# Two graph layers on one core: tables rounded in halves, clears moved, list loads reordered, four units of look-ups ahead

### What is the reference?

```python
# layer 0: h1..h4 are typed projections of x, w5e a typed projection of the edge features
num = jnp.sum(h3[edge_dst] * (h4[edge_src] + w5e), axis=-1)
score = jax.nn.softmax((num / jnp.sqrt(HEAD_DIM))[:, None], axis=-1)[:, 0]
msg = score[:, None] * (h2[edge_src] + w5e)
out = h1 + jax.ops.segment_sum(msg, edge_dst, num_segments=n)
# layer 1: messages relu(x[src] + edge_feats @ We + be) + EPS, softmax over each node's edges
zmax = jax.ops.segment_max(z, dst, num_segments=n)
ez = jnp.exp(z - zmax[dst])
agg = jax.ops.segment_sum(m * (ez / denom[dst]), dst, num_segments=n)
out = (node_feats + agg) @ Wm + bm
```

### What was edited?

The first rounding of the tables and what follows from it are done in two halves, with separate counts of `s_rounded` and `s_left`. The clears of `h3d`, `run` and `merge` move ahead of the bounds loop; the small index work for the middle node moves behind the first two selections. The first four list loads move ahead of the weight loads, the fifth ahead of the wait for the zero fill. `PICK_LEAD` goes from 3 to 4, and the pieces in the loop from 6.9 to 6.5 tiles. TensorE waits for the weights after the look-ups ahead instead of before them.

```diff
@@ -66,7 +66,8 @@
 FEATS1 = 4
 ROUND = float(2 ** 23)
 MIDDLE = N_NODES // 2
-PICK_LEAD = 3
+KHALVES = (slice(0, KT), slice(KT, NT))
+PICK_LEAD = 4
 PICK_RING = 6
 PICKED = sorted([*range(0, CHUNKS, 2), 13, 25, 37, 49, 61, 73, 85])
 PICKS = len(PICKED)
@@ -74,7 +75,7 @@
 PIECES = [(u * NT + a, u * NT + b) for u in range(PICK_LEAD) for a, b in ((0, KT), (KT, NT))]
 AHEAD_PIECES = len(PIECES)
 while PIECES[-1][1] < UNITS * NT:
-    PIECES.append((PIECES[-1][1], min(UNITS * NT, PICK_LEAD * NT + round(6.9 * (len(PIECES) - AHEAD_PIECES + 1)))))
+    PIECES.append((PIECES[-1][1], min(UNITS * NT, PICK_LEAD * NT + round(6.5 * (len(PIECES) - AHEAD_PIECES + 1)))))
 
 
 def gnn_program(nc, t, out):
@@ -432,6 +433,9 @@
             sp.wait_ge(s_sel, NT)
             for a, b in ((0, WHOLE), (WHOLE, NP)):
                 sp.dma_start(of_node[a:b], H[a:b, :, C:3 * C]).then_inc(s_h24, 16)
+            sp.wait_ge(s_slots, 48)
+            for u in range(SLOTS):
+                sp.dma_start(slots_of_unit(u), rows_of_unit(u)).then_inc(slots_in[u], 16)
             sp.wait_ge(s_wzero, 2)
             for h in range(2):
                 b = h * C
@@ -443,9 +447,6 @@
             sp.dma_start(wm[C:C + 1, :], t["bm"]).then_inc(s_weights, 16)
             for z in range(ZEROS_EARLY, ZEROS_NEXT):
                 sp.dma_start(flat[z], zeros[:, :]).then_inc(s_injzero, 16)
-            sp.wait_ge(s_slots, 48)
-            for u in range(SLOTS):
-                sp.dma_start(slots_of_unit(u), rows_of_unit(u)).then_inc(slots_in[u], 16)
             for z in range(ZEROS_NEXT, ZEROS):
                 sp.dma_start(flat[z], zeros[:, :]).then_inc(s_injzero, 16)
 
@@ -477,12 +478,13 @@
                 load_features0(c, 0, halves(c))
                 load_keep(c, 0, halves(c))
 
-            sp.wait_ge(s_injzero, 16 * ZEROS)
-            sp.dma_start(idx[:, RING:CHUNKS, :], all_idx[:, RING:CHUNKS, :]).then_inc(s_idx[1], 16)
-
             def load_pick(u):
                 sp.wait_ge(hot_ready[0], last_piece(u - SLOTS) + 1)
                 sp.dma_start(slots_of_unit(u), rows_of_unit(u)).then_inc(slots_in[u % SLOTS], 16)
+
+            load_pick(SLOTS)
+            sp.wait_ge(s_injzero, 16 * ZEROS)
+            sp.dma_start(idx[:, RING:CHUNKS, :], all_idx[:, RING:CHUNKS, :]).then_inc(s_idx[1], 16)
 
             sp.wait_ge(s_fix_row, 1)
             sp.wait_ge(s_inj, 16 * NT)
@@ -494,7 +496,7 @@
 
             for c in range(2, CHUNKS):
                 s, r = c % 2, c // 2
-                for u in range(SLOTS, UNITS):
+                for u in range(SLOTS + 1, UNITS):
                     if c == max(2, first_piece(u) - AHEAD_PIECES - 3):
                         load_pick(u)
                 load_features0(s, r, halves(c))
@@ -667,10 +669,11 @@
                 act.activation(H[:, i, :].rearrange("p (q c) -> p q c", q=4)[:, 0::3, :],
                                bank[(NT + i) % 4][0:NP, 0:2 * C].rearrange("p (q c) -> p q c", q=2), ACT.Copy).then_inc(s_sel, 1)
             act.wait_ge(s_sel, 2 * NT)
-            act.activation(by_table(table0[0]), H_by_table, ACT.Copy).then_inc(s_rounded, 1)
-
-            act.wait_ge(s_left, 1)
-            act.activation(table0[1], left0, ACT.Copy).then_inc(s_rounded, 1)
+            for at in KHALVES:
+                act.activation(by_table(table0[0][:, at, :]), H_by_table[:, at, :, :], ACT.Copy).then_inc(s_rounded, 1)
+            for half, at in enumerate(KHALVES):
+                act.wait_ge(s_left, half + 1)
+                act.activation(table0[1][:, at, :], left0[:, at, :], ACT.Copy).then_inc(s_rounded, 1)
 
             def exponents(s, r, c):
                 act.wait_ge(diff_ready[s], r + 1)
@@ -748,7 +751,7 @@
 
             act.wait_ge(s_x1, GROUPS)
             act.activation(table[0][:, 0:NT, :], x1, ACT.Copy).then_inc(s_rounded, 1)
-            act.wait_ge(s_left, 3)
+            act.wait_ge(s_left, 5)
             act.activation(table[1][:, 0:NT, :], across, ACT.Copy).then_inc(s_rounded, 1)
 
             def messages(s, r, c):
@@ -844,8 +847,6 @@
             for i in range(NT):
                 ins = pe.matmul(bank[0][0:1, 0:C], mid_mask[:, i:i + 1], H[:, i, 3 * C:4 * C], start=(i == 0), stop=(i == NT - 1))
             ins.then_inc(s_h3, 1)
-            pe.wait_ge(s_weights, 16 * 10)
-            pe.wait_ge(s_mb_i, 1)
 
             def add_rows(s, c, which):
 
@@ -928,9 +929,12 @@
                                     start=True, stop=True)
                 ins.then_inc(runT[s], 1)
 
-            pe.wait_ge(s_left, 2)
             for p in range(AHEAD_PIECES):
+                if p < 2:
+                    pe.wait_ge(s_left, 3 + p)
                 pick0(p)
+            pe.wait_ge(s_weights, 16 * 10)
+            pe.wait_ge(s_mb_i, 1)
             for c in range(-1, CHUNKS - 2):
                 if AHEAD_PIECES + c + 1 < len(PIECES):
                     pick0(AHEAD_PIECES + c + 1)
@@ -982,7 +986,7 @@
                                         is_transpose=True, start=True, stop=True)
                     ins.then_inc(runT[s], 1)
 
-            pe.wait_ge(s_left, 4)
+            pe.wait_ge(s_left, 6)
             for half in range(2):
                 pick(0, half)
             for c in range(-2, CHUNKS + 1):
@@ -1115,6 +1119,15 @@
             then(dve.tensor_copy(shift[:, 1:NP], ident[0:NP, 0:NP - 1]))
             then(dve.tensor_copy(slot_of[:, :], slot_i[:, :]))
 
+            for s in range(2):
+                dve.memset(h3d[s][:, :], 0.0)
+                then(dve.memset(run[s][:, :], 0.0))
+            then(dve.memset(merge[:, :, :], 0.0))
+            for h in range(2):
+                for b in range(SPLIT):
+                    at = slice(b * C, (b + 1) * C)
+                    then(dve.tensor_copy(merge[at, h, h * C:(h + 1) * C], ident[at, at]))
+
             for i in range(NT):
                 dve.wait_ge(s_got[group_of(i)], 16 * size(group_of(i)))
                 ins = dve.tensor_scalar(le[i % 4][:, 0:ROW], found[:, i, :], node[:, i:i + 1], 0.0, ALU.is_le, ALU.add,
@@ -1141,30 +1154,25 @@
             then(dve.scalar_tensor_tensor(in_row[:, :], node[:, :], float(DUMP), in_row[:, :], ALU.add, ALU.mult))
             then(dve.tensor_tensor(tmp_n[:, :], tmp_n[:, :], in_row[:, :], ALU.add))
             dve.tensor_copy(first_i[0:NP, :], tmp_n[:, :]).then_inc(s_first_i, 1)
-            dve.wait_ge(s_h3, 1)
-            dve.tensor_copy(fix[0:1, :], bank[0][0:1, 0:C]).then_inc(s_fix_row, 1)
-            dve.wait_ge(s_mbps, 1)
-            dve.tensor_scalar(cross_i[:, :], bank[2][:, 0:1], 2.0, 1.0, ALU.mult, ALU.add)
-            dve.tensor_tensor(mb_i[:, :], bank[2][0:C, 0:1], lane[:, :], ALU.add).then_inc(s_mb_i, 1)
-            then(dve.tensor_tensor(last_row[:, :], last_row[:, :], has_edges[:, :], ALU.mult))
-            then(dve.tensor_scalar(last_i[0:NP, :], last_row[:, :], float(EP), None, ALU.add))
-            then(dve.tensor_tensor(last_row[:, :], last_row[:, :], not_cross[:, :], ALU.mult))
-            dve.tensor_scalar(last1_i[0:NP, :], last_row[:, :], float(EP), None, ALU.add).then_inc(s_last_i, 1)
-
-
-            for s in range(2):
-                dve.memset(h3d[s][:, :], 0.0)
-                then(dve.memset(run[s][:, :], 0.0))
-            then(dve.memset(merge[:, :, :], 0.0))
-            for h in range(2):
-                for b in range(SPLIT):
-                    at = slice(b * C, (b + 1) * C)
-                    then(dve.tensor_copy(merge[at, h, h * C:(h + 1) * C], ident[at, at]))
-
-            dve.wait_ge(s_rounded, 1)
-            dve.tensor_tensor(by_table(left0), H_by_table, by_table(table0[0]), ALU.subtract).then_inc(s_left, 1)
-            dve.wait_ge(s_rounded, 2)
-            dve.tensor_tensor(table0[2], left0, table0[1], ALU.subtract).then_inc(s_left, 1)
+
+
+
+            def left_over(half):
+
+                at = KHALVES[half]
+                dve.wait_ge(s_rounded, 1 + half)
+                dve.tensor_tensor(by_table(left0[:, at, :]), H_by_table[:, at, :, :], by_table(table0[0][:, at, :]),
+                                  ALU.subtract).then_inc(s_left, 1)
+
+            def lowest(half):
+
+                at = KHALVES[half]
+                dve.wait_ge(s_rounded, 3 + half)
+                dve.tensor_tensor(table0[2][:, at, :], left0[:, at, :], table0[1][:, at, :], ALU.subtract).then_inc(s_left, 1)
+
+            left_over(0)
+            left_over(1)
+            lowest(0)
 
             def one_hot0(p):
 
@@ -1235,7 +1243,19 @@
                 dve.tensor_tensor_scan(run[s][:, :], keep_late[s][:, :], p_prob[:, :], run[1 - s][:, CH - 1:CH],
                                        ALU.mult, ALU.add).then_inc(run_ready[s], 1)
 
-            for p in range(AHEAD_PIECES + 1):
+            one_hot0(0)
+            lowest(1)
+            one_hot0(1)
+            dve.wait_ge(s_h3, 1)
+            dve.tensor_copy(fix[0:1, :], bank[0][0:1, 0:C]).then_inc(s_fix_row, 1)
+            dve.wait_ge(s_mbps, 1)
```

(11 more changed lines are left out.)

### What does the profiler show before the change?

One profiled execution on the slowest core, in us unless ns is written; L12 is line 12 of the kernel. 1 busy time (PEld: TensorE's weight loads), 2 busy tenths in 40 slices (PEclk: granted clock), 3 DMA queues, 4 the chain that ended last, 5 costly groups with the idle time before them and its releaser, 6 DMA issues.

```text
span 1811.9 us, 28657 instructions
## 1 busy us (share of the span) xinstructions
PE 1627.9 (90%) x8720; PEld 1029.6 (57%) x8720; DVE 1629.2 (90%) x3313; ACT 784.8 (43%) x1508; POOL 1319.1 (73%) x1377
## 2 busy tenths in 40 slices
PE   6598999999999999999860799999999999999946
PEld 6545666666666666666550355555555555555535
DVE  6645999999999999999877599999999999999985
ACT  4202333333333333333331366666666666666651
POOL 6777777777777777777755677777777777777744
PEclk9799999999999999999975899999999999999965
DMA  9975565656666666566652266666666666666641
GB/s 312 373 205 149 169 185 170 183 171 183 173 180 171 183 175 179 175 178 173 183 151 67 65 185 187 186 187 184 184 184 185 185 186 185 185 185 185 179 138 49
DMA packets 216628, 322.18 MB, mean 178 GB/s; under 512 B 62017, under 2 KB 124026, under 8 KB 216347
## 3 DMA queue, kind: packets, MB, share of 16 engines
q1 hardware_dynamic: 128556, 147.55, 27.2%
q0 software_dynamic: 44016, 70.01, 18.6%
q10 hardware_dynamic: 43904, 102.79, 15.1%
HBM read 186.93 MB, written 133.22 MB: 177 GB/s over the span
## 4 chain that ended last, share of the span: by engine, by line
POOL 42%; PE 38%; issue 14%; DMA 2%; DVE 2%; ACT 1%; SPq 0%; ACTq 0%; DVEq 0%; POOLq 0%
POOL rows L609 31%; PE wide L872 20%; POOL block L599 5%; PE wide L881 4%; PE wide L854 4%; PE bank L927 2%; PE bank L909 2%; PE bank L918 2%; PE bank L894 2%; POOL block L585 2%; POOL rows L599 1%; POOL d_inj L619 1%; POOL typed L629 1%; PE wide L859 1%; DMA feat<-in_ea16x3T 1%
## 5 line engine op out<-in xcount | busy, mean ns | idle before, releaser
L609 POOL DMA_INDIRECT rows<-d_x,idx x588 | 557.4, 948 | 186.3 <-issue 178.8
L599 POOL DMA_INDIRECT block<-d_h,idx x496 | 480.9, 970 | 151.1 <-issue 150.5
L970 PE MATMUL wide<-late,ntype_i 125*128 125x512 bf16 x975 | 220.9, 382 | 49.7 <-DVE ntype_i L1318 49.7
L872 PE MATMUL wide<-late,typed 125*128 125x512 bf16 x728 | 219.5, 383 | 18.8 <-DVE late L1178 18.8
L970 PE MATMUL wide<-edge_lists,ntype_i 125*128 125x512 bf16 x936 | 209.9, 379 | 0.0
L599 POOL DMA_INDIRECT rows<-d_h,idx x176 | 169.1, 961 | 53.6 <-issue 53.6
L690 ACT ACTIVATE keep_late<-keep 128x512 bf16<-128x512 bf16 x98 | 61.8, 630 | 332.2 <-DVE run L1235 332.2
L872 PE MATMUL wide<-edge_lists,typed 125*128 125x512 bf16 x672 | 199.9, 379 | 0.7 <-DVE late L1178 0.7
L970 PEld LDWEIGHTS wide<-late,ntype_i 125*128 125x128 bf16 x975 | 96.2, 99 | 156.2 <-DVE ntype_i L1318 50.1
L981 PE MATMUL wide<-ident,block 128*128 128x128 f32 x784 | 142.5, 307 | 37.9 <-DVE block L1358 29.3
L776 ACT ACTIVATE bank<-prob_wide 128x512 f32<-128x512 f32 x98 | 59.0, 602 | 211.7 <-DVE block L1358 208.9
(11 more groups left out here) (227 smaller groups left out, 3328.8 us busy)
## 6 DMA issues: line engine op xcount, KB each, us to landing
d_run<-block ACTq DMA_DIRECT2D x98, 512.0 KB
d_inj<-zeros SPq DMA_DIRECT2D x28, 896.0 KB, 15.0
inj<-d_inj SPq DMA_DIRECT2D x98, 256.0 KB
d_run<-stage ACTq DMA_DIRECT2D x98, 256.0 KB
feat<-in_ea16x3T SPq DMA_DIRECT2D x196, 96.0 KB
types<-d_type SPq DMA_DIRECT2D x196, 64.0 KB
keep<-d_keep SPq DMA_DIRECT2D x196, 64.0 KB
keep<-d_pen SPq DMA_DIRECT2D x196, 64.0 KB
```

The costliest lines, as they stand in the source:

```text
L599: pool.indirect_dma_start(out=ring[c % RING][:, j, h, :], out_offset=None, in_=d_h24, in_offset=bass.IndirectOffsetOnAxis(ap=idx[:, c, at: ...
L609: pool.indirect_dma_start(out=rows1[c % RING1][:, j, h, :], out_offset=None, in_=d_x1, in_offset=bass.IndirectOffsetOnAxis(ap=idx[:, c, at ...
L872: ins = pe.matmul(p_pick[s][:, 0:cols], table0[n][:, k, :], hot0[b][:, k - b * KT, 0:cols], start=(k == 0 and n == 0), stop=(k == NT - 1 a ...
L970: ins = pe.matmul(p_hot[s], table[q][:, SPLIT * k:SPLIT * (k + 1), :].rearrange("p b c -> p (b c)"), hot[s][:, k, :], start=(k == 0 and q ...
```

### How fast was the old version?

| what | us |
|---|---|
| time, median of 3 runs (lowest, highest) | 1813.62 (1812.79, 1814.25) |
| the profiled execution's own time | 1813.69 |
| its span | 1811.9 |
| PE / DVE / POOL busy in the span | 1627.9 / 1629.2 / 1319.1 |
| PE / DVE / ACT / POOL busy, 240 to 700 us | 460.0 / 444.1 / 164.0 / 349.1 |
| subtractions L1165 and L1167 on DVE: start, length | 73.27, 3.49 and 79.70, 3.49 |
| gathers on POOL beside them: start, length | 73.53, 4.05 and 80.38, 3.62 |
| a gather elsewhere: length, and the gap to the next | 0.94, 0.30 |
| 21 look-up matmuls in the loop; one turn of the loop | 4.53; 8.28 |
| store of `d_h24` issued; ten weight loads; four list loads issued | 38.7; 44.5 to 50.8; 54.0 to 60.2 |
| DMA share, 44-48, 48-51, 51-54, 54-57 us | 1.01, 0.56, 0.89, 1.01 |
| first `inj` loads issued | 145.3 |
| last gather of the first layer starts | 938.0 |
| last store of the first layer starts | 957.2 |

### Did it help?

The kernel needs nearly the same time, 0.32% more.

| what | before | after |
|---|---|---|
| median of 11 runs, us | 1813.82 | 1819.03 |
| lowest, highest, us | 1811.96, 1815.55 | 1817.18, 1824.69 |
| profiled execution's own time; its span, us | 1813.69; 1811.9 | 1819.61; 1817.8 |
| PE / DVE / POOL busy in the span, us | 1627.9 / 1629.2 / 1319.1 | 1636.4 / 1627.5 / 1321.9 |
| first scatter into `d_inj` starts, us | 110.66 | 110.12 |

The ratio is 1.0032, with a 95% interval of 1.0022 to 1.0041: 5.2 us slower.

What follows compares the result with a forecast made beforehand. GpSimd's gather stream was taken to bound the first layer, so faster TensorE work gained 0; 1813.6 us plus 1 for a later scatter minus 0.5 for small overlaps gave 1814.0 us, range 1810.0 to 1819.0.

Steps and rivals of the forecast that it cites:

- In the first layer GpSimd sets the pace: First layer: GpSimd's 672 row gathers, 854.7 us with gaps, set its end; a faster TensorE only waits longer.
- The step that failed: First layer's loop: smaller pieces save TensorE some 0.26 of 8.28 us per chunk, 23 us over the layer; the end gains 0.
- the two gathers that the subtractions before the loop stretched: Before the loop: whole-table subtractions stretched two gathers to 4.05 and 3.62 us instead of 0.94, 5.8 us in all.
- The prologue: Before the loop: look-ups start at 74 instead of 87.28 us; the fourth unit adds 16.2 us, ending near 145 us.
- The start of the scatter: Before the loop: GpSimd's scatter, at 110.66 us before the change, starts about 1 us later behind a later zero fill.
- The gain beside the subtractions: Before the loop: halved subtractions may cost GpSimd's gathers 2 us less, but this turns into a wait for the zero fill.
- The strongest way to a slower kernel: Zero fill delayed the full 6 us, or GpSimd waits for ring buffers at chunks 8 and 9: 1818.5 us; slower had 0.18.

### Why was the prediction wrong?

I forecast no change, 1814.0 us within 1810.0 to 1819.0. It came out at 1819.03 us, 0.32% slower, just outside the range, and 0.18 was all I gave to slower.

The main cause: with look-up pieces of 6.5 instead of 6.9 tiles VectorE's mask of the edge features, an operation of 0.75 us once a turn, comes round in a rhythm in which it more often runs at the moment at which it holds off a GpSimd gather. Such a gather takes mostly 1.29 us instead of 0.94. Gathers over 1.15 us rose from 21 to 39, and GpSimd's stream of gathers, which sets the end of the first layer, ended 5.6 us later. With 6.9 tiles put back alone the kernel took 1815.3 us; with the mask turned into a product of 0.42 us it took 1804.7 us and no gather of the loop was over 1.15 us; with the same 6.5 tiles a turn in another order it took 1816.6 us.

Point by point:

- "In the first layer GpSimd sets the pace": right, and the best-founded part. TensorE's wait for gathered rows rose from 6.5 to 19.7 us, and making the stream end 14.0 us sooner, with the shorter product in place of the mask, took 14.3 us out of the time.
- The step that failed: the smaller pieces were to save 0.26 us of 8.28 us per chunk, all ahead of a GpSimd that does not get faster, so that the end gains 0. The shorter turn was there (8.00 us after, 8.22 before, mean of 40 turns), and it gave nothing, but GpSimd got slower: its gathers in the loop took 608.3 us instead of 602.5. I had priced the two gathers that the subtractions before the loop stretched, but put the same effect at nothing inside the loop, as if an engine that waits for no semaphore of another were independent of it. The page told otherwise: its gathers had means of 970 and 961 ns where an undisturbed one takes 0.94 us. Of this the two long gathers of the prologue explain 5.8 us, or 12 ns of the 970; nearly all of the rest, 9.2 us in the loop, was already time under the mask, and I did not ask what it was or whether the change would move it.
- The prologue: right in its parts. Look-ups were put at 74 us and began at 74.40. The start of the scatter was put 1 us later and came 0.5 us sooner. The gain beside the subtractions turned into a wait for the zero fill, of 2.17 us, as forecast. With the halves, the moved clears and the sooner list loads, but three units ahead and pieces of 6.9 tiles as before, the kernel took 1813.7 us, unchanged.
- The strongest way to a slower kernel, a late zero fill or GpSimd waiting for ring buffers at chunks 8 and 9, put at 1818.5 us, had nearly the right time and the wrong reasons. The zero fill was not late, and GpSimd entered chunk 8 0.2 us ahead of before. A wait for the ring at chunk 9 did turn up, of 2.58 us, but in a run with pieces of 6.7 tiles; none is in the trace of the changed kernel.

How the rhythm locks is a reading of the trace, not tested apart from it. A gather and its gap take 1.25 us. Turns of 6, 7, 7 and 6 tiles put the masks 7.84, 8.11, 8.20 and 7.85 us apart: 32.0 us for four. In that time GpSimd does 25 gathers, 31.2 us, and two that are stretched by 0.35 and one by 0.09 us fill it to 32.0. So the stretching itself makes the pattern return to the same phase, and pairs of long gathers come every 32.0 us from 167.78 to 559.68 us. Then one turn takes 8.36 us and the pattern shifts; why was not found, and TensorE's first wait for rows comes only at 671 us. The phases say the same: 35 of the 96 masks of the loop after the change start 0.9 to 1.0 us behind the start of a gather, just where they stretch the next one by a third of a microsecond, against 16 before. In the kernel before about half of the masks started together with a gather (28 within 0.06 us) or some 0.7 us behind its start (20), where they stretch it by nothing and the next one by 0.1 us at most. It had 21 stretched gathers, where evenly spread phases would give some 27, an estimate from the window of 0.34 us in which the traces show more than 1.15 us, in a step of 1.25 us, for 98 turns.

The Trainium skill has this in "SBUF — State Buffer", section "Who interferes with whom": a VectorE instruction with two SBUF inputs contends with a GpSimd instruction that reads SBUF, since its second input comes through the read port that the two share. The traces agree as far as the mask and the subtractions go: the gather reads its index list from SBUF and ended 0.81 to 0.83 us past the end of the mask in 276 of 278 cases. They do not show that the second input is what matters, because a product with one SBUF input held the gather in the same way in 35 of 35 cases; nor do they show which port it is. What they do set apart are operations with an input in PSUM, which held none. The same section of the Trainium skill infers that a `tensor_tensor` does not stall DMAs issued by GpSimd; there the measurements differ, with a gather of 4.05 us beside a subtraction of 3.49 us.

What stays open: with four units ahead and 6.9 tiles the kernel took 1815.3 us, with three units 1813.7 us, with 25 and 19 stretched gathers and nearly equal ends of the stream (937.9 and 937.7 us). With four units the last store of the layer came 1.8 us later. Whether the fourth unit costs this was not told apart from the scatter of runs; by the medians it is 1.6 us, a third of the loss. The changed kernel shows the same: its last store moved by 6.9 us, 5.6 of it with the stream, and 1.3 us because it came 20.5 us behind the last gather and not 19.2. Four units alone are not the reason, since with them and the shorter product the distance is 18.9 us.

### What carries over to other kernels?

An engine that waits for nobody can still be slowed by a neighbour. If the stream that sets the end has a mean above its undisturbed length, find out which operation of the other engine runs at those moments before judging a change of that engine as free: here 9 us of such collisions lay in the kernel before, and a 3% shorter turn of the other engine raised them to 15. Where two periodic streams meet like this, a loop length is tuned by trying several, or, better, the operation that does the holding is made shorter: 0.42 us for 0.75 was worth 14 us in the changed kernel, measured with a mask that leaves its selection out. And when an experiment swaps one operation for another, look whether the new one still does a little of what it was to remove; a count with a threshold (here 1.15 us) can hide it.

### What did the runs show of the hardware that was not expected?

- An indirect DMA on GpSimd takes 0.94 us undisturbed. It was held off by a VectorE operation with no input in PSUM that had begun before it and was still running some 0.13 us after its start, and then ended 0.81 to 0.83 us after that operation did. If the operation started together with the gather or later, the gather took 0.94 us, and the mask of mostly 0.75 us took 0.81 us at most.
- One or two SBUF inputs made no difference here: the mask with two held 276 of 278 gathers that it met so, the product with one 35 of 35, the selections with one 43 of 46. The product cost little because it is short, 0.42 us: over the loop of the changed kernel 0.9 us, against 15.3 us under the mask.
- VectorE operations with an input in PSUM, of 0.66 to 1.28 us, held none in 1697 such meetings.
- Pairs of stretched gathers came in a pattern of 32.0 us that held for some 390 us, though VectorE's loop and GpSimd's gathers have no common beat in the program.
